# Step sizes of a state-space scan by ScalarE's Softplus, and ternary weight chunks placed anew

### What is the reference?

```python
def _L1_xattn_ref(hidden_states, z, in_proj_w, conv_w, conv_b, x_proj_w, dt_proj_w, dt_proj_b, A_log, D):
    ...
    x = silu(xc + conv_b[None, :, None])
    x_dbl = jnp.einsum('bdl,ed->bel', x, x_proj_w)
    dt_low, Bm, Cm = jnp.split(x_dbl, [dt_rank, dt_rank + d_state], axis=1)
    dt = jnp.einsum('brl,dr->bdl', dt_low, dt_proj_w)
    dt = jax.nn.softplus(dt + dt_proj_b[None, :, None])
...
def _L0_ffn_ref(x, w_gate, w_up, w_down):
    ...
    h = jax.nn.silu(jnp.einsum('bsh,hi->bsi', x, w_gate)) * jnp.einsum('bsh,hi->bsi', x, w_up)
    h_sparse = _sparsify_2to4(h)
    return jnp.einsum('bsi,ih->bsh', h_sparse, w_down)
...
def _weight_quant(w):
    scale = 1.0 / jnp.clip(jnp.mean(jnp.abs(w)), 1e-05, None)
    wq = jnp.clip(jnp.round(w * scale), -1.0, 1.0) / scale
```

### What does the change do?

The first stage's ScalarE writes the finished step sizes into `scan_dt` with the activation Softplus, straight from the products' banks with the bias; VectorE's relu and ScalarE's absolute value, one of each for each of the four tiles, go. A Softplus of one column stands ahead, and the four skip copies (`scan_y`) now come before the two copies that feed the step products. In the first feed-forward the exp, the ln, the six series operations of VectorE in each block, and two of GpSimd's operations in each block go. The ternary chunks behind the sixteen pieces were (2, 2, 2, 2), (0, 1, 1, 2), (1, 1, 2, 2), (1, 1, 2, 2) and become (2, 2, 2, 2), (1, 1, 2, 2), (1, 2, 2, 2), (2, 1, 0, 0).

```diff
--- before.py
+++ after.py
@@ -47,7 +47,6 @@
 NS = 16
 DTR = 16
 NCONV = 4
-SMALL = 2.0 ** -7
 
 
 FF0 = 2048
@@ -166,7 +165,7 @@
 
         a = sems("cross_a", "load q_ps k_ps q_in k_in e_ps e_max e_exp e_rec norm ps in")
 
-        m = sems("scan_in", "load pad x_ps x_in t1 t2 t3 conv u xd_ps d_in bc dt_ps dt_relu dt_abs y st_bc")
+        m = sems("scan_in", "load pad x_ps x_in t1 t2 t3 conv u xd_ps d_in bc dt_ps dt y st_bc")
         s = dict(f.s, **sems("att0", "ident_load small_load x_load0 x_load1 x_load2 load0 load1 aw_load0 aw_load1 aw_load2 wo_load aw_hi aw_lo_a aw_lo_b power norm "
                              "xt_ps hi lo q_ps q_in kv_ps kv_in prod dot mx sub ex sm rc probs pv sum1 att "
                              "at_ps at_in o_ps x_add t_load0 t_load1 t_load2 t_load3 t_sum"))
@@ -213,6 +212,7 @@
         xin = flat[:, 0:PAD].rearrange("p (c t) -> p c t", c=CT)
         xw, dtw = flat[:, PAD:PAD + XW], flat[32:48, PAD + XW:PAD + XW + DI]
         u, dt, ta, logs = g.u, g.dt, g.soft_t, g.soft_ln
+        loaded = sb("softplus_loaded", [P, 1])
 
         NRAW = 4
         traw, t_load = sb("ternary_abs", [P, NRAW, CH]), [s[f"t_load{k}"] for k in range(NRAW)]
@@ -381,9 +381,9 @@
                     act.copy(dlow[32:48], low_bank[32:48]).then_inc(m["d_in"], 1)
                     act.copy(bc[:], low_bank[0:32]).then_inc(m["bc"], 1)
 
-                def step_abs(ct):
-                    act.wait_ge(m["dt_relu"], ct + 1)
-                    act.activation(ta[:, ct], dt_bank[ct][:], ACT.Abs, bias=dt_b(ct)).then_inc(m["dt_abs"], 1)
+                def step_size(ct):
+                    act.wait_ge(m["dt_ps"], ct + 1)
+                    act.activation(dt[:, ct], dt_bank[ct][:], ACT.Softplus, bias=dt_b(ct)).then_inc(m["dt"], 1)
 
                 def cross_query():
                     act.wait_ge(s["small_load"], 48)
@@ -463,10 +463,12 @@
                             magnitudes()
                     if p == NP + 1:
                         silu(3)
+                act.activation(loaded[:], g.one[:], ACT.Softplus)
+                for ct in range(CT):
+                    act.activation(g.y[:, ct], u[:, ct, HALF:], ACT.Copy, scale=skip(ct)).then_inc(m["y"], 1)
                 step_hi()
                 for ct in range(CT):
-                    act.activation(g.y[:, ct], u[:, ct, HALF:], ACT.Copy, scale=skip(ct)).then_inc(m["y"], 1)
-                    step_abs(ct)
+                    step_size(ct)
 
             @block.gpsimd
             def _(pool):
@@ -598,10 +600,6 @@
                             last = dve.scalar_tensor_tensor(out=dst[:, ct], in0=xin[:, ct, t:t + NT], scalar=conv_w(ct, t),
                                                             in1=src[:, ct], op0=ALU.mult, op1=ALU.add)
                         last.then_inc(m["conv" if t == 3 else f"t{t + 1}"], 1)
-
-                def step_relu(ct):
-                    dve.wait_ge(m["dt_ps"], ct + 1)
-                    dve.tensor_scalar(dt[:, ct], dt_bank[ct][:], dt_b(ct), 0.0, ALU.add, ALU.max).then_inc(m["dt_relu"], 1)
 
                 def cross_key():
                     dve.wait_ge(s["small_load"], 48)
@@ -694,8 +692,6 @@
                     if end:
                         dve.wait_ge(s["o_ps"], p)
                         dve.tensor_tensor(g.X[:, p - 1], g.X[:, p - 1], op[:], ALU.add).then_inc(s["x_add"], 1)
-                for ct in range(CT):
-                    step_relu(ct)
 
             @block.tensor
             def _(pe):
@@ -861,7 +857,7 @@
 def stage_ffn0(nc, g):
     with ExitStack() as ctx:
         sb, ps, sems = tensors(nc, ctx)
-        s = sems("ffn0", "wg_hi wg_lo wd_load0 wd_load1 wd_hi wd_lo gu_ps sg h a cm t1 t2 hs h_hi h_lo down o_ps x_add exp ln soft sum dt du input "
+        s = sems("ffn0", "wg_hi wg_lo wd_load0 wd_load1 wd_hi wd_lo gu_ps sg h a cm t1 t2 hs h_hi h_lo down o_ps x_add du input "
                          "t_load0 t_load1 t_load2 t_load3 ones t_tot t_mean t_mrec t_scaled t_step t_quant t_store0 t_store1 t_store2 t_store3")
         M = 4
         GU = 2 * KD * P
@@ -871,7 +867,6 @@
         wgu = sb("ffn0_wgu", [P, RING, 2, GU], F32R)
         wd = sb("ffn0_wd", [P, 2, M, 2, D], F32R)
         xt = g.xt
-        series = sb("ffn0_series", [P, NT])
         sg = sb("ffn0_sg", [P, 2, NT])
         h = sb("ffn0_h", [P, 2, M, NT])
         a = sb("ffn0_abs", [P, M, NT])
@@ -894,7 +889,7 @@
             return C0 - 1, slice(0, HALF) if v == C0 - 1 else slice(HALF, NT)
 
 
-        BESIDE = (2, 2, 2, 2) + (0, 1, 1, 2) + (1, 1, 2, 2) + (1, 1, 2, 2)
+        BESIDE = (2, 2, 2, 2) + (1, 1, 2, 2) + (1, 2, 2, 2) + (2, 1, 0, 0)
 
         def chunks(n):
 
@@ -951,13 +946,7 @@
                 def scan_inputs(ct):
 
                     dt, u = g.dt[:, ct], g.u[:, ct]
-                    pool.wait_ge(s["ln"], 1)
-                    pool.tensor_tensor(dt, dt, g.soft_ln[:, ct], ALU.add).then_inc(s["sum"], 1)
                     pool.tensor_scalar(u[:, 0:HALF], u[:, 0:HALF], g.started[:, 0:1], None, ALU.mult).then_inc(s["du"], 1)
-                    pool.wait_ge(s["soft"], 6 * ct + 6)
-                    pool.wait_ge(s["sum"], ct + 1)
-                    pool.tensor_tensor(dt, dt, series[:], ALU.add).then_inc(s["dt"], 1)
-                    pool.wait_ge(s["dt"], ct + 1)
                     pool.wait_ge(s["du"], ct + 1)
                     pool.tensor_tensor(u, u, dt, ALU.mult).then_inc(s["input"], 1)
 
@@ -1006,9 +995,6 @@
 
                 gu_hi(0)
                 gu_hi(1)
-                act.activation(g.soft_t[:], g.soft_t[:], ACT.Exp, scale=-1.0).then_inc(s["exp"], 1)
-                act.wait_ge(s["exp"], 1)
-                act.activation(g.soft_ln[:], g.soft_t[:], ACT.Ln, bias=g.one[:, 0:1]).then_inc(s["ln"], 1)
                 for c in range(C0):
                     if c:
                         h_abs(c - 1)
@@ -1079,28 +1065,6 @@
                     dve.wait_ge(s["h_hi"], v + 1)
                     lo_part(dve, hh[:, 1, :, cols], h[:, c % 2, :, cols], hh[:, 0, :, cols]).then_inc(s["h_lo"], 1)
 
-                def softplus(ct, part):
-
-                    t, steps = g.soft_t[:, ct], 6 * ct
-                    if part == 0:
-                        if ct == 0:
-                            dve.wait_ge(s["exp"], 1)
-                        if ct:
-                            dve.wait_ge(s["dt"], ct)
-                        dve.tensor_scalar(series[:], t, -0.25, 1.0 / 3.0, ALU.mult, ALU.add).then_inc(s["soft"], 1)
-                        dve.wait_ge(s["soft"], steps + 1)
-                        dve.tensor_tensor(series[:], series[:], t, ALU.mult).then_inc(s["soft"], 1)
-                    elif part == 1:
-                        for n, term in ((2, -0.5), (3, 1.0)):
-                            dve.wait_ge(s["soft"], steps + n)
-                            dve.scalar_tensor_tensor(out=series[:], in0=series[:], scalar=term, in1=t, op0=ALU.add, op1=ALU.mult).then_inc(s["soft"], 1)
-                    elif part == 2:
-                        dve.wait_ge(s["soft"], steps + 4)
-                        dve.wait_ge(s["ln"], 1)
-                        dve.tensor_tensor(series[:], series[:], g.soft_ln[:, ct], ALU.subtract).then_inc(s["soft"], 1)
-                        dve.wait_ge(s["soft"], steps + 5)
-                        dve.scalar_tensor_tensor(out=series[:], in0=t, scalar=SMALL, in1=series[:], op0=ALU.is_lt, op1=ALU.mult).then_inc(s["soft"], 1)
-
                 def means():
 
                     dve.wait_ge(s["t_tot"], 1)
@@ -1139,7 +1103,6 @@
                         dve.tensor_tensor(h[:, c % 2, j], sg[:, j % 2], up[j % 2][:], ALU.mult).then_inc(s["h"], 1)
                         if c and j == 2:
                             h_lo(c - 1)
-                        softplus(c, j)
                         for q in chunks(M * c + j):
                             ternary(q)
                 for v in (C0 - 1, C0):
```

### What did one profiled run look like?

The page is one execution under the profiler, slowest core; times in us unless marked ns, Lnnn a source line. Parts: engine busy times, 40 slices in busy tenths (PEclk is TensorE's granted clock), DMA queues, the critical chain, the costliest instruction groups (busy, mean ns, idle before and its releaser), DMA issues. The chain is left out here.

```text
span 743.4 us, 8247 instructions; the slowest of 8 cores (730.3 to 743.4 us)
## 1 busy us (share of the span) xinstructions
PE 616.2 (83%) x2618; PEld 455.8 (61%) x2618; DVE 538.8 (72%) x814; ACT 392.8 (53%) x704; POOL 397.6 (53%) x362
## 2 busy tenths in 40 slices
PE   1958898869969989975666798999999999999655
PEld 0747663327747868754644586777777777777322
DVE  2586547534899899974846578888888888876365
ACT  4445552667525343415525567576767676666122
POOL 2153553004677465411525899778787878765100
PEclk9998987657768999997869999999999999999969
DMA  8711551316844436213041432323232322210060
GB/s 239 251 41 40 141 152 44 97 42 193 264 155 160 155 87 203 80 53 121 0 103 29 123 118 65 86 67 94 55 101 66 94 61 54 54 39 1 0 234 28
DMA packets 33770, 74.15 MB, mean 100 GB/s; under 512 B 5776, under 2 KB 11152, under 8 KB 33088
## 3 DMA queue, kind: packets, MB, share of 16 engines
q1 hardware_dynamic: 33728, 73.63, 33.8%
HBM read 62.41 MB, written 4.92 MB: 91 GB/s over the span
## 5 line engine op out<-in xcount | busy, mean ns | idle before, releaser
L1789 DVE TENSOR_TENSOR_SCAN scan_state<-scan_da,scan_state 128x512 f32<-128x512 f32 x64 | 102.6, 1604 | 10.0 <-POOL scan_state L1615 8.8
L1615 POOL TENSOR_TENSOR scan_state<-scan_u,scan_rows_b 128x512 f32<-128x512 f32 x64 | 102.3, 1599 | 10.6 <-DMA scan_rows_c<-bc_dram 10.6
L1626 POOL TENSOR_TENSOR scan_state<-scan_state,scan_rows_c 128x256 f32<-128x256 f32 x64 | 53.8, 840 | 60.7 <-DVE scan_state L1789 60.7
L1771 DVE TENSOR_REDUCE pair_nmax<-pair_s 128x1 f32<-128x512 f32 x64 | 43.8, 684 | 39.3 <-PE pair_s L1883 38.9
L112 POOL TENSOR_TENSOR ffn_wgu<-down_raw,ffn_wgu 128x1024 fp32r<-128x1024 f32 x14 | 36.9, 2635 | 65.3 <-ACT ffn_wgu L984 65.3
L1907 PE MATMUL pair_o<-pair_pt,pair_v 128*128 128x256 f32 x256 | 63.0, 390 | 4.4 <-DVE X L1784 4.4
L1907 PEld LDWEIGHTS pair_o<-pair_pt,pair_v 128*128 128x128 f32 x256 | 49.3, 195 | 14.8 <-issue 7.1
L1709 ACT COPY pair_pt<-pair_t 128x512 f32<-128x512 f32 x64 | 37.4, 585 | 34.3 <-PE pair_t L1924 34.3
L1628 POOL TENSOR_TENSOR scan_y<-scan_y,scan_state 128x256 f32<-128x256 f32 x64 | 52.4, 819 | 5.0
L1891 PE MATMUL pair_o<-pair_wo,pair_ot 128*128 128x512 f32 x112 | 52.6, 592 | 0.0
L1681 ACT ACTIVATE pair_probs<-pair_s,pair_nmax 128x512 f32<-128x512 f32 x64 | 44.0, 688 | 8.1 <-DVE pair_nmax L1771 8.1
(11 more groups left out here) (342 smaller groups left out, 1831.8 us busy)
## 6 DMA issues: line engine op xcount, KB each, us to landing
ternary_abs<-in_ffn_w SPq DMA_DIRECT2D x24, 352.0 KB, 4.5
ternary_raw<-in_ffn_w SPq DMA_DIRECT2D x24, 352.0 KB, 4.7
down_raw<-in_ffn_w SPq DMA_DIRECT2D x16, 512.0 KB, 5.3
pair_raw_q<-in_pair_w SPq DMA_DIRECT2D x8, 576.0 KB, 5.0
wq_dram<-ternary_quant SPq DMA_DIRECT2D x24, 176.0 KB, 2.0
wq<-wq_dram SPq DMA_DIRECT2D x3, 1408.0 KB, 11.5
ffn_draw<-in_ffn_w SPq DMA_DIRECT2D x16, 256.0 KB, 3.8
pair_wo<-in_pair_w SPq DMA_DIRECT2D x8, 512.0 KB, 5.0
```

The costliest lines, as they stand in the source:

```text
L1615: pool.tensor_tensor(st[:, m % 3], g.u[:, ct], rows_b[:, n % NROW], ALU.mult).then_inc(s["dbu"], 1)
L1626: pool.tensor_tensor(own, own, rows_c[:, n % NROW], ALU.mult).then_inc(s["z"], 1)
L1771: dve.tensor_reduce(nmax[:, q:q + 1], sc[q % 2][:], AX_X, ALU.max, negate=True).then_inc(s["nmax"], 1)
L1789: dve.tensor_tensor_scan(st[:, n % 3], da[:, n % 2], st[:, n % 3], 0.0, ALU.mult, ALU.add).then_inc(s["scan"], 1)
```

### What were the times without the change?

| | us |
|---|---|
| measured time, median of 2 runs | 750.72 (748.4 to 753.03) |
| the profiled execution's own time | 745.15 |
| span of its slowest core (core 7) | 743.4 |
| spans of the eight cores | 730.3 to 743.4 |
| PE busy, share of the span | 616.2, 83% |
| VectorE busy | 538.8, 72% |
| ScalarE busy | 392.8, 53% |
| GpSimd busy | 397.6, 53% |

### What was predicted before the run?

TensorE was taken as the floor, idle where VectorE is late with the hidden tile. Terms 3 + 1 + 4.7 - 1 - 0.5 = 7.2 us took 750.7 to about 743.5 us, range 737 to 750.

### What happened to the run time?

Faster: a run takes 1.2% less time than it did.

| | us |
|---|---|
| before, median of 10 runs | 749.62 |
| after, median of 11 runs | 738.88 |
| ratio of after to before | 0.9883, 95% interval 0.9842 to 0.9924 |
| the profiled execution of after: own time, span | 742.43, 740.6 (core 7) |
| VectorE, ScalarE, GpSimd busy in it | 509.6, 387.5, 384.0 |

What follows compares the result with a forecast made beforehand.

Steps and rivals of the forecast that it cites:

- What exp and ln were worth: First feed-forward: taking exp, ln and their two table loads off ScalarE, hidden behind the third weight piece's load, gains nothing.
- The first hidden tile of block 1: First feed-forward, block 1: less GpSimd work beside VectorE's four rank operations (7.76 us) gives back 3 of a 7.3 us gap.
- Blocks 1 and 2: First feed-forward, block 2: the series stands ahead of a 3.0 us gap, so removing it gives 1 us.
- The tail: End of the first feed-forward: without series and chunks the last comparison starts 4.7 us earlier, and the chain behind it follows.
- The chunks' new places: First feed-forward: three ternary chunks moved into blocks 1 and 2, one to block 3's front, cost about 1 us of wait.
- The first stage: End of the first stage: table load and four copies ahead of the feeding copy, mostly regained by shorter chains; 0.5 us lost.

### Why was the prediction right, and where its steps were off?

The forecast was 743.5 us, 7.2 us less than the 750.7 us taken for the kernel before, as a sum of five terms. The measured ratio was 0.9883 (0.9842 to 0.9924) of a median of 749.6 us, or 8.8 us less. By stretches of the profiles the first feed-forward gained 9.3 us and began 2.1 us later, 7.1 us in all. The total held, but that is luck in part: the term that was to give most gave less than half, the loss in the first stage was several times its term, and two places that were counted low or not at all made up for them.

**Main cause of the measured outcome.** The first feed-forward took 173.6 us before and 164.3 us after (mean of eight cores), because TensorE waits there for VectorE's hidden tile, and both VectorE's series and the GpSimd operations that hold VectorE up are gone. With VectorE's six series operations per block put back on a spare tile the stage took 170.2 us and the kernel 1.0016 of the time before; with GpSimd's two operations put back alone 166.1 us and 0.9988; with both back 175.1 us and 1.0068. The two together account for the whole gain. They don't simply add: 5.9 and 1.8 us of the stage alone, 10.8 together. With one of them back, the times rose by more than the stage did (some 10 us for the series, some 8 for GpSimd's part, each uncertain by about 4); for the second this is more than the uncertainty, and no run shows why.

**What exp and ln were worth: nothing, as forecast.** With both other parts back and exp, ln and their table loads still out, nothing of the gain was left. After as before, ScalarE waits in that place for the third weight piece.

**The first hidden tile of block 1: 3 us earlier forecast, 4.0 us measured, but more than half of it elsewhere.** The forecast was that four rank operations of VectorE, 7.76 us long beside busy GpSimd, would give 3 us back with less work there. The stretch from the start of the stage to block 1's first hidden tile went from 50.8 to 46.8 us. The part with the rank operations, behind block 0's last hidden tile, gave 1.7 us (18.0 to 16.3); with GpSimd's two operations put back alone it was 17.9 again, and with the series put back alone 16.3. So the mechanism is shown, at about half the forecast size: the rank operations only fell from 7.76 to 5.59 us on the slowest core (6.7 to 5.5 in the mean), and TensorE's 7.31 us gap there became 5.88. The other 2.3 us came from block 0, which the forecast had not counted: on six of eight cores TensorE waited there for the hidden tile, 2.26 us on the slowest, and after the change only one core did, for 0.5 us. That part is the series: with it put back alone block 0 took 32.7 us, against 32.8 before and 30.5 after.

With GpSimd's two operations back the rank operations took 7.73 to 7.77 us on six of eight cores, with no more work on VectorE. By the Trainium skill's page "SBUF — State Buffer", section "Who interferes with whom", a VectorE instruction with two SBUF inputs and a GpSimd instruction that reads SBUF can't run together, and the second waits for the first to end. The trace agrees: four rank operations take 1.43 us where GpSimd stands still, and where it has a row of 1.4 to 2.8 us operations they end with that row.

**Blocks 1 and 2: 1 us forecast, 3.3 us measured.** The stretches between the first hidden tiles of blocks 1, 2 and 3 shrank from 34.2 and 38.2 to 33.1 and 36.0 us; with the series put back alone they were 33.9 and 37.9. The term took only the series work ahead of one 3.0 us gap. All six operations stand in VectorE's order, and the last two of a block also ran long beside GpSimd (2.88 and 1.66 us in block 1, where the series operations ahead of them that read two tiles took 0.69 to 0.7).

**The tail: 4.7 us forecast, 1.9 us measured; this step failed.** The forecast said that an earlier last hidden tile moves the rest with it. The last block's comparison did come early: 19.8 us behind the block's first hidden tile instead of 25.1, so 5.3 us, near the 4.7 of the forecast. But ScalarE's copy of the split tile then waited 8.76 us for the down products of block 2, which read the same buffer, and TensorE's gap only fell from 4.61 to 2.45 us. From block 3's first hidden tile to the end it went from 50.4 to 48.4 us. With a buffer of its own for the last block's split tile the gap was 1.05 us, and the stretch 45.0 us, 5.4 us less than before. The wait was in the source and not in the trace of before, where VectorE came last. The forecast even had the number: it put the end of those down products at 316.5 us, and a copy that stood at 318.70 us, moved 4.7 us ahead, would have been due near 314.

**The chunks' new places: 1 us of cost forecast, 1.7 us by the profiles.** With the old places and all else changed the kernel took 0.9897 (0.9857 to 0.9937) of the time before, and the stage 162.7 us against 164.3. The three chunks taken out of the last block were in time that the shared buffer made idle anyway; in blocks 1 and 2 they stand ahead of tiles that TensorE waits for. That the re-placing costs anything is seen in profiles only; the times show just that it isn't where the gain comes from. The stretches above hold this cost already.

**The first stage: 0.5 us of loss forecast, 4.1 us measured in the mean; this step failed.** From the copy of the last transposed tile to the last step size it took 7.2 to 9.8 us before (9.1 on the slowest core) and 12.3 us on every core after. The next stage began only 2.1 us later, as what runs ahead of that chain ended 2.0 us earlier in the profile of after, with the same code; without that difference between executions the profiles would show a gain of some 5 us instead of 7.1, and not the 8.8 of the times. The forecast had the shorter chain per tile give most of the loss back. The table load, the first activation and four copies ahead of the feeding copy took 3.1 us, and the shorter chain didn't give them back, because the four step products, now 1.71 us apart, set the pace once they have begun, and not ScalarE: it waits 1.02 us for each of the last three. With the feeding copy moved ahead of the load and the skip copies put between the step sizes, the same chain took 7.2 to 8.2 us, and the next stage began 4.6 us earlier than in the changed kernel; the times of that kernel are too uncertain to confirm a gain (0.9877, 0.9788 to 0.9967).

### What carries over to other kernels?

Before you take the whole of a shortened chain as gain, list in the source every wait of the steps behind it, and ask when each would be met: a wait for a buffer's reader shows in no trace in which another engine is later. Work on GpSimd beside a saturated VectorE costs VectorE's time, so count both when either goes. Activations and table loads that are moved into idle time of ScalarE still belong behind the copy that feeds TensorE.

### What did the runs show of the hardware?

- A change of ScalarE's function set costs 1.31 us in all here, from the end of the operation ahead of it to the start of the first Softplus: the load began 0.02 us after the operation ahead of it ended (150.68 to 150.70 us), and the Softplus 1.29 us later. The Trainium skill's page "ScalarE: Activation LUTs", section "What ACT_TABLE_LOAD costs", gives about 1283 ns for the load, which every trace here shows, and a drain of about 1380 ns on top, which does not appear in these.
- Behind TensorE's pause of 4.38 us in the first stage all work ran at the lower clock. On core 5 the granted clock was 1.00 before the pause (the upper level, 2.4 GHz), 1.00 and then 0.69 in the stretches that hold it, and 0.50 behind it (the lower level, 1.2 GHz), and the step products came 1.71 us apart; so they did on all eight cores of each of the six kernels with this pause. Where the pause was 1.28 us and the clock 1.00, on core 5 of the kernel with the feeding copy first, they came 0.86 us apart. With the short pause the clock fell too, but on most cores only at the last product or behind it.
- Softplus on a 128x512 tile out of a PSUM bank took 0.69 us, the same as the absolute value before it.
